# A selective-scan block with modulation and three small networks on one core: step sizes of batches 1 to 5 made in the first step, skip and residual carried by matmuls

## Chip, core and metric

One core of one Trainium2 chip runs the program. The metric is the device time of one execution in microseconds (us). Before the change three runs took 342.75 us in the median (341.14 to 343.56).

Engines: PE is TensorE (matmuls; PEld its weight loads), DVE VectorE, ACT ScalarE, POOL GpSimd, SP SyncE, which issues the DMAs. Each runs its own instructions in the order in which the program lists them; semaphores connect them.

## What is computed

Input x has 8 batches of 512 tokens with 128 channels, all in fp32. Cut to what matters:

```python
h = layernorm(x) * (1 + ca) + sa                      # ca, sa, ga, sb, cb, gb from c, per batch
xc, z = split(h @ W_in.T); xs = silu(conv3(xc))
dt = softplus(dt_param @ W_dt.T + b_dt) + 1e-5        # step size, from xs
B, Cp = xs @ W_B.T, xs @ W_Cp.T                       # 16 states each
s[n] = exp(-A[n] * dt) * s[n] + B[n] * dt * xs        # scan over the 512 tokens, n = 0..15
y = (Cp @ W_C.T) * sum_n s[n] + D_param * xs          # the second term is the skip
x2 = x + ga * (y @ W_out.T) * silu(z)
h2 = layernorm(x2) * (1 + cb) + sb
out = x2 + gb * (shared(h2) + expert_0_or_1(h2))      # three networks 128 -> 512 -> 128 with relu
```

## The kernel before

Channels lie on the 128 partitions and the tokens of one batch (512) along the free axis, so each state of each batch is one scan instruction on VectorE, 128 in all.

A prologue makes the first layer norm, the projections x and z, and the convolution for all eight batches. Then a loop of steps follows, one per batch i. In step i the 16 scans of batch i run; beside them batch j = i - 1 goes through its output and the second layer norm into the first tiles of its networks, and batch f = i - 2 through the rest of its networks. A network tile is a hidden matmul (`hidden`, L400), a relu on ScalarE (L616) and an output matmul (`output`, L409) that accumulates in one PSUM bank; a batch has 12 tiles. Five of them (`EARLY_TILES`) are done in step j + 1, seven in step j + 2. After the last scan a tail (`last_steps`) does what is left: seven tiles of batch 6, the output and the norm of batch 7, its 12 tiles.

The order of the work is written out by hand. Each engine has its own loop over the 16 places `s` of a step, and an `if` per operation says at which place it stands.

- ScalarE makes `decay` (L533, exp of the step size times -A) for each scan, at most three ahead (`A_RING`), and between the decays the relus, the square, logarithm and exponential of the norm (L592, L596, L600), the modulation to h2 (L608), the scaling of the finished net (L623), the copies of B (L500) and u (L525) and four instructions of the step size (L506, L510, L515, L519).
- VectorE runs the scans (L816), products of B and u for five pairs of states (L803), the step size sum (`dt_sum`, L769), two instructions that join C, state sum and skip (`combine`, L833 and L835), two for the residual (L840, L847), x_norm (L853) and the expert mask (L861).
- GpSimd runs the products of the other three pairs (L917), u (L926), seven adds of two states at once into `s_acc` (L937), the sum of its two halves (L943), the last residual out = net + x2 (L949) and the second expert's mask (L955).
- TensorE runs, per step, the C projection (L364), output projection (L368), centring (L372), variance (L380), B projection (L349), gate (L385), step size projection (L357) and 12 tiles. Step sizes and B of batch i + 2 are made in step i, and `dt_ring` holds two of them.
- SyncE stores B to memory (L201) and spreads its rows over the partitions (L210), pair by pair, one batch ahead, and stores the results (L214).

Places that set the waits in the text: a scan of a pair needs its product, its decay, and the `s_ring` slot four pairs back added up; `dt_log` is one buffer, so one step size at a time is in work; `misc` is one PSUM bank for step size, C, output, centring and gate.

## Time and profile before

| | us |
|---|---|
| median of 3 runs | 342.75 |
| profiled execution | 342.79 |
| its span on the core | 341.0 |
| PE busy (592 instructions) | 271.2 (80%) |
| DVE busy (348) | 259.8 (76%) |
| POOL busy (118) | 228.2 (67%) |
| ACT busy (347) | 216.2 (63%) |
| mean granted clock of TensorE | 0.91 |

The span is what the trace covers; the profiled execution took 1.8 us more than it. Busy time is the time in which an engine worked on an instruction; its instructions can overlap a little at their ends. A busy PE isn't PE at its peak. The trace tells for idle time which other engine ended it.

### The profile page before, as it was taken

To read this page: it belongs to the slowest core of one execution; us is meant where nothing else is said; L and a number is where in the kernel's file an instruction comes from. 1 tells how busy PE (TensorE), PEld (TensorE's weight loads), DVE (VectorE), ACT (ScalarE), POOL (GpSimd) and SP (SyncE) were. 2 spreads that over 40 slices of the span, in tenths; PEclk is the share of its full clock that TensorE was granted. 3 is DMA by queue.
4 is the path that set the end of the run, shared out by engine and by line. 5 is a ranking of instruction groups with operands and counts; after the bars stand their busy time and mean duration, and the time that the engine had idled before them with its cause. 6 is when DMAs were issued, how large, how long until landed. Compare 5 with 4: busy or idle time off the path is not lost.

```text
span 341.0 us, 2632 instructions
## 1 busy us (share of the span) xinstructions
PE 271.2 (80%) x592; PEld 109.7 (32%) x592; DVE 259.8 (76%) x348; ACT 216.2 (63%) x347; POOL 228.2 (67%) x118
## 2 busy tenths in 40 slices
PE   3799933004799969996999699699959995999995
PEld 3344400001144414432442244144414441443441
DVE  5594579999968998999899889978996998712000
ACT  1057996573558577858876886768676656534442
POOL 1412606999997799979979997998799877400100
PEclk9999995555569999999999999979987998999999
DMA  8946606744523326515441653154233000000000
GB/s 215 374 208 242 254 3 253 247 140 162 173 83 122 125 58 233 174 65 165 177 154 31 219 185 126 65 215 150 96 78 141 0 0 32 0 0 0 33 0 31
DMA packets 16048, 42.87 MB, mean 126 GB/s; under 512 B 1632, under 2 KB 6112, under 8 KB 15904
## 3 DMA queue, kind: packets, MB, share of 16 engines
q1 hardware_dynamic: 15744, 42.28, 36.5%
q10 hardware_dynamic: 288, 0.42, 0.4%
q8 instruction: 5, 0.08, 0.1%
q14 instruction: 11, 0.09, 0.1%
HBM read 40.34 MB, written 2.36 MB: 125 GB/s over the span
## 4 chain that ended last, share of the span: by engine, by line
PE 58%; ACT 18%; DVE 10%; issue 8%; POOL 2%; DMA 2%; SPq 1%; DVEq 0%; ACTq 0%; POOLq 0%
PE bank L400 22%; PE bank L409 20%; DVE s_ring L816 4%; PE bank L385 3%; PE bank L364 3%; ACT bank L533 2%; POOL s_acc L937 2%; ACT g_ring L616 2%; DMA wsq_sb<-in_wsq 2%; ACT h L608 2%; PE bank L372 2%; PE bank L368 2%; DVE bu_ring L803 2%; ACT net_sb L623 2%; DVE x_norm L853 1%
## 5 line engine op out<-in xcount | busy, mean ns | idle before, releaser
L816 DVE TENSOR_TENSOR_SCAN s_ring<-bank,bu_ring 128x512 f32<-128x512 f32 x128 | 152.2, 1213 | 19.0 <-ACT bank L533 18.5
L937 POOL TENSOR_TENSOR s_acc<-s_acc,s_ring 128x1024 f32<-128x1024 f32 x47 | 110.6, 2353 | 19.1 <-DVE s_ring L816 17.7
L616 ACT ACTIVATE g_ring<-bank,cols_sb 128x512 f32<-128x512 f32 x96 | 66.0, 688 | 67.2 <-PE bank L400 67.1
L400 PE MATMUL bank<-h,w_sb 128*128 128x512 f32 x192 | 102.9, 627 | 0.0
L409 PE MATMUL bank<-g_ring,w_sb 128*128 128x512 f32 x192 | 99.2, 602 | 0.0
L533 ACT ACTIVATE bank<-dt_ring,a_neg 128x512 f32<-128x512 f32 x128 | 87.4, 688 | 14.2 <-DVE s_ring L816 13.8
L917 POOL TENSOR_TENSOR bu_ring<-b_rep,u_two 128x1024 f32<-128x1024 f32 x24 | 56.6, 2360 | 0.1
L400 PEld LDWEIGHTS bank<-h,w_sb 128*128 128x128 f32 x192 | 38.7, 201 | 50.1 <-issue 48.9
L409 PEld LDWEIGHTS bank<-g_ring,w_sb 128*128 128x128 f32 x192 | 35.8, 193 | 51.5 <-issue 42.1
L803 DVE TENSOR_TENSOR bu_ring<-b_rep,bank 128x1024 f32<-128x1024 f32 x40 | 48.0, 1199 | 0.0
L937 POOL TENSOR_TENSOR s_acc<-s_ring 128x1024 f32<-128x1024 f32 x8 | 18.9, 2360 | 13.9 <-DVE s_ring L816 13.9
L949 POOL TENSOR_TENSOR out_sb<-net_sb,x_two 128x512 f32<-128x512 f32 x7 | 8.9, 1269 | 27.7 <-ACT net_sb L623 27.7
L385 PE MATMUL bank<-h,gate_rep 128*128 128x512 f32 x16 | 11.7, 822 | 19.4 <-ACT h L608 19.4
L364 PE MATMUL bank<-xs_all,m_c 128*128 128x512 f32 x16 | 9.7, 693 | 18.3 <-DVE dt_ring L769 18.3
L871 DVE TENSOR_TENSOR out_sb<-net_sb,x_two 128x512 f32<-128x512 f32 x1 | 0.7, 693 | 23.0 <-ACT net_sb L623 23.0
L911 POOL TENSOR_TENSOR a_rstd<-a_var,half_neg 128x8 f32<-128x8 f32 (+1 forms) x5 | 7.0, 1397 | 14.7 <-DVE a_var L715 14.7
L926 POOL TENSOR_TENSOR u_two<-dt_ring,xs_all 128x512 f32<-128x512 f32 x8 | 10.2, 1274 | 9.4 <-DVE dt_ring L769 9.4
L380 PE MATMUL bank<-sq,mean_mat 128*128 128x512 f32 x16 | 9.8, 700 | 4.8 <-ACT sq L592 4.8
L592 ACT ACTIVATE sq<-bank 128x512 f32<-128x512 f32 x8 | 4.8, 597 | 12.9 <-PE bank L372 12.9
L349 PE MATMUL bank<-xs_all,wsq_sb 128*16 128x512 f32 x14 | 8.4, 682 | 5.7 <-ACT b_sb L500 3.5
L357 PE MATMUL bank<-xs_all,m_dt 128*128 128x512 f32 x14 | 8.3, 678 | 4.7 <-DVE dt_ring L769 4.7
L474 ACT ACTIVATE zs_all<-bank,mod 128x512 f32<-128x512 f32 x8 | 6.1, 776 | 9.3 <-DVE b_gb L753 6.0
(97 smaller groups left out, 255.7 us busy)
## 6 DMA issues: line engine op xcount, KB each, us to landing
b_rep<-b_dram SPq DMA_DIRECT2D x64, 512.0 KB, 4.6
x_res<-in_xT SPq DMA_DIRECT2D x1, 2048.0 KB, 11.6
outT<-out_sb SPq DMA_DIRECT2D x8, 256.0 KB, 2.1
s_ring<-in_x SPq DMA_DIRECT2D x3, 512.0 KB, 8.0
w_sb<-in_w SPq DMA_DIRECT2D x2, 768.0 KB, 7.2
s_ring<-in_x SPq DMA_DIRECT2D x2, 256.0 KB, 4.0
wmod_sb<-in_wmod ACTq DMA_DIRECT2D x1, 384.0 KB, 3.8
b_dram<-b_sb SPq DMA_DIRECT2D x8, 32.0 KB, 3.9
```

What stands on the lines that cost most here:

```text
L364: nc.tensor.matmul(misc, m_c[:], seq(xs_all, j), start=True, stop=True).then_inc(c_mm, 1)
L380: nc.tensor.matmul(var_bank(j), mean_mat[:], sq2[:], start=True, stop=True).then_inc(var2_mm, 1)
L385: nc.tensor.matmul(misc, gate_rep[:], h2[:, 0], start=True, stop=True).then_inc(gate_mm, 1)
L400: nc.tensor.matmul(hidden_bank(n), w1_sb[:, e, m * 128:(m + 1) * 128], h2[:, e], start=True, stop=True).then_inc(hid_mm, 1)
L409: nc.tensor.matmul(net_out, w2_sb[:, e, m], g_ring[:, n % G_RING], start=(t == 0), stop=(t == TILES - 1)).then_inc(net_mm, 1)
L533: nc.scalar.activation(bank[:, q % A_RING, :], dt_ring[:, i % DT_RING], ACT.Exp, scale=a_neg[:, n:n + 1]).then_inc(decay_done, 1)
L616: nc.scalar.activation(g_ring[:, n % G_RING], hidden_bank(n), ACT.Relu, bias=col("b1", t)).then_inc(hid_done, 1)
L803: nc.vector.tensor_tensor(bu_ring[:, (GROUPS * i + g) % BU_RING], b_rep[:, g], u_ps.unsqueeze(1).to_broadcast([128, PAIR, T]), ALU.mult).t ...
L816: nc.vector.tensor_tensor_scan(s_ring[:, group % S_RING, n % PAIR], bank[:, q % A_RING, :], bu_ring[:, group % BU_RING, n % PAIR], 0.0, AL ...
L917: nc.gpsimd.tensor_tensor(bu_ring[:, (GROUPS * i + g) % BU_RING], b_rep[:, g], u_two[:, i % 2].unsqueeze(1).to_broadcast([128, PAIR, T]), ...
L926: nc.gpsimd.tensor_tensor(u_two[:, p % 2], dt_ring[:, p % DT_RING], seq(xs_all, p), ALU.mult).then_inc(u_done, 1)
L937: nc.gpsimd.tensor_tensor(s_acc[:], first, s_ring[:, (GROUPS * i + g) % S_RING], ALU.add).then_inc(added, 1)
```

## The change

The diff touches five things.

1. **Step sizes and B of batches 1 to 5 are made in step 0** instead of two steps ahead each, those of batches 6 and 7 in steps 1 and 2. `dt_all` holds all eight step sizes, and `dt_sum` no longer waits for a slot of it.
2. **The skip is a matmul.** GpSimd scales W_out by D_param once (`w_skip`). The output projection is then two matmuls that accumulate, `w_skip` by xs and `w_out` by y, and `combine` is one instruction.
3. **The last residual is a matmul.** GpSimd makes one diagonal matrix 1/gb per batch (`gb_diag`). The net's PSUM bank begins with that matrix by x2, and scaling by gb then gives out = x2 + gb * net; the result is written straight to `out_sb`, and the adds on GpSimd and VectorE go.
4. **The state sum ends otherwise.** GpSimd adds pairs 0 to 6 (six adds), sums the halves (`sum_pair`) and adds the two states of pair 7 one by one (`add_state`). After the last batch VectorE adds the very last state.
5. **New places.** A step has 32 places, a scan at each even one, and a table says where each operation stands. Six tiles of a batch instead of five are early. In the prologue loads, projections and silus change their order.

```diff
-ADDS = GROUPS - 1
+ADDS = GROUPS - 2
-EARLY_TILES = 5
+EARLY_TILES = 6
+PLACES = 2 * STATES
+AT = {"c": 31, "combine": 3, "o": 6, "x2": 7, "cen": 9, "sq": 8, "var": 11, "rstd": 10, "xn2": 14, "h2": 14,
...
+FIRST_DT_AT = {1: 0, 2: 7, 3: 16, 4: 21, 5: 26}
-DT_RING = 2
+FIRST_STEP = 5
...
-        dt_ring = sb("dt_ring", [128, DT_RING, T])
+        dt_all = sb("dt_all", [128, BATCH, T])
...
             def c_projection(j):
-                pe.wait_ge(dt_done, min(j + 3, BATCH))
+                pe.wait_ge(dt_done, min(j + FIRST_STEP + 1, BATCH))
...
             def out_projection(j):
                 pe.wait_ge(y_done, j + 1)
-                nc.tensor.matmul(misc, w_out, y_sb[:], start=True, stop=True).then_inc(o_mm, 1)
+                nc.tensor.matmul(misc, w_skip[:], seq(xs_all, j), start=True, stop=False)
+                nc.tensor.matmul(misc, w_out, y_sb[:], start=False, stop=True).then_inc(o_mm, 1)
...
             def output(b, t):
                 n = TILES * b + t
-                if t == 0 and b > 0:
-                    pe.wait_ge(net_scaled, b)
+                if t == 0:
+                    if b > 0:
+                        pe.wait_ge(out_done, b)
+                    nc.tensor.matmul(net_out, gb_diag[:, b], x2_two[:, b % 2], start=True, stop=False)
                 pe.wait_ge(hid_done, n + 1)
...
             def scale_net(f):
                 act.wait_ge(net_mm, TILES * f + TILES)
                 if f > 0:
-                    act.wait_ge(out_done, f)
-                nc.scalar.activation(net_sb[:], net_out, ACT.Identity, bias=b2_gb[:, f:f + 1],
-                                     scale=mod[:, 5, f:f + 1]).then_inc(net_scaled, 1)
+                    act.wait_ge(stored, 16 * f)
+                nc.scalar.activation(out_sb[:], net_out, ACT.Identity, bias=b2_gb[:, f:f + 1],
+                                     scale=mod[:, 5, f:f + 1]).then_inc(out_done, 1)
...
             def dt_sum(p, projected):
                 dve.wait_ge(dt_ln, p + 1)
                 dve.wait_ge(dt_relu, p + 1)
-                if p >= DT_RING:
-                    dve.wait_ge(decay_done, STATES * (p - DT_RING + 1))
-                    dve.wait_ge(u_done, p - DT_RING + 1)
...
             def last_sum():
-                i, g = LAST, GROUPS - 1
-                dve.wait_ge(scan_done, STATES * BATCH)
-                dve.wait_ge(added, ADDS * i + g - 1)
-                nc.vector.tensor_tensor(s_acc[:], s_acc[:], s_ring[:, (GROUPS * i + g) % S_RING],
-                                        ALU.add).then_inc(last_added, 1)
-                dve.wait_ge(last_added, 1)
-                nc.vector.tensor_tensor(s_sum[:], s_acc[:, 0], s_acc[:, 1], ALU.add).then_inc(sum_done, 1)
+                q = STATES * BATCH - 1
+                dve.wait_ge(scan_done, q + 1)
+                dve.wait_ge(sum_part, 2 * BATCH)
+                nc.vector.tensor_tensor(s_sum[:], s_sum[:], s_ring[:, (q // PAIR) % S_RING, PAIR - 1],
+                                        ALU.add).then_inc(sum_done, 1)
             def combine(j):
                 dve.wait_ge(c_mm, j + 1)
                 dve.wait_ge(sum_done, j + 1)
-                nc.vector.tensor_tensor(misc, misc, s_sum[:], ALU.mult).then_inc(cs_done, 1)
-                dve.wait_ge(cs_done, j + 1)
-                nc.vector.scalar_tensor_tensor(y_sb[:], seq(xs_all, j), col("d"), misc,
-                                               ALU.mult, ALU.add).then_inc(y_done, 1)
+                nc.vector.tensor_tensor(y_sb[:], misc, s_sum[:], ALU.mult).then_inc(y_done, 1)
...
             def sum_pair(i):
                 pool.wait_ge(added, ADDS * i + ADDS)
                 if i > 0:
-                    pool.wait_ge(cs_done, i)
-                nc.gpsimd.tensor_tensor(s_sum[:], s_acc[:, 0], s_acc[:, 1], ALU.add).then_inc(sum_done, 1)
-            def residual2(f):
...
+                    pool.wait_ge(y_done, i)
+                nc.gpsimd.tensor_tensor(s_sum[:], s_acc[:, 0], s_acc[:, 1], ALU.add).then_inc(sum_part, 1)
+            def add_state(i, k):
+                q = STATES * (i + 1) - PAIR + k
+                pool.wait_ge(sum_part, 2 * i + 1 + k)
+                pool.wait_ge(scan_done, q + 1)
+                nc.gpsimd.tensor_tensor(s_sum[:], s_sum[:], s_ring[:, (q // PAIR) % S_RING, k],
+                                        ALU.add).then_inc(sum_part if k == 0 else sum_done, 1)
...
+            def gate_diagonals():
+                pool.wait_ge(mod_done, 2)
+                pool.wait_ge(ld_ident, 16)
+                for b in range(BATCH):
+                    nc.gpsimd.tensor_tensor(gb_diag[:, b], ident_sb[:], gb_inv[:, b:b + 1].to_broadcast([128, 128]),
+                                            ALU.mult).then_inc(diag_set, 1)
```

What moves is told by the order of each engine's instructions. On TensorE, from the output projection of a batch to its first tiles, in a middle step (before: L368 output projection, L372 centring, L380 variance, L349 B projection, L385 gate, L400 and L409 the two matmuls of a tile):

```order
L368 MATMUL bank<-y_sb,wsq_sb 128x512
L400 MATMUL bank<-h,w_sb 128x512
L409 MATMUL bank<-g_ring,w_sb 128x512
L400 MATMUL bank<-h,w_sb 128x512
L409 MATMUL bank<-g_ring,w_sb 128x512 x2
L372 MATMUL bank<-x_two,cen 128x512
L380 MATMUL bank<-sq,mean_mat 128x512
L349 MATMUL bank<-xs_all,wsq_sb 16x512
L385 MATMUL bank<-h,gate_rep 128x512
```

The same stretch in the changed kernel (L389 and L390 output projection, L394 centring, L402 variance, L407 gate, L422 and L434 the matmuls of a tile, L431 the diagonal):

```order
L389 MATMUL bank<-xs_all,w_skip 128x512
L390 MATMUL bank<-y_sb,wsq_sb 128x512
L422 MATMUL bank<-h,w_sb 128x512
L434 MATMUL bank<-g_ring,w_sb 128x512
L394 MATMUL bank<-x_two,cen 128x512
L422 MATMUL bank<-h,w_sb 128x512
L434 MATMUL bank<-g_ring,w_sb 128x512
L402 MATMUL bank<-sq,mean_mat 128x512
L422 MATMUL bank<-h,w_sb 128x512
L434 MATMUL bank<-g_ring,w_sb 128x512 x2
L407 MATMUL bank<-h,gate_rep 128x512
```

One tile now stands ahead of the centring, one between centring and variance and one behind the variance; before, all rest tiles stood ahead of the centring and the B projection alone behind the variance.

On VectorE, the end of step 0 and the begin of step 1, first before (L803 product, L816 scan, L769 step size sum):

```order
L816 SCALAR_TENSOR_TENSOR s_ring<-bank,bu_ring 128x512
L769 SCALAR_TENSOR_TENSOR dt_ring<-dt_log,bank 128x512
L816 SCALAR_TENSOR_TENSOR s_ring<-bank,bu_ring 128x512 x2
L803 TENSOR_TENSOR bu_ring<-b_rep,bank 128x1024
L816 SCALAR_TENSOR_TENSOR s_ring<-bank,bu_ring 128x512 x2
L803 TENSOR_TENSOR bu_ring<-b_rep,bank 128x1024
L816 SCALAR_TENSOR_TENSOR s_ring<-bank,bu_ring 128x512 x6
L803 TENSOR_TENSOR bu_ring<-b_rep,bank 128x1024
L816 SCALAR_TENSOR_TENSOR s_ring<-bank,bu_ring 128x512 x2
```

then after (L829 product, L845 scan, L795 step size sum, L860 the combine):

```order
L829 TENSOR_TENSOR bu_ring<-b_rep,bank 128x1024
L845 SCALAR_TENSOR_TENSOR s_ring<-bank,bu_ring 128x512
L795 SCALAR_TENSOR_TENSOR dt_all<-dt_log,bank 128x512
L829 TENSOR_TENSOR bu_ring<-b_rep,bank 128x1024
L845 SCALAR_TENSOR_TENSOR s_ring<-bank,bu_ring 128x512 x3
L795 SCALAR_TENSOR_TENSOR dt_all<-dt_log,bank 128x512
L845 SCALAR_TENSOR_TENSOR s_ring<-bank,bu_ring 128x512 x2
L795 SCALAR_TENSOR_TENSOR dt_all<-dt_log,bank 128x512
L829 TENSOR_TENSOR bu_ring<-b_rep,bank 128x1024 x2
L845 SCALAR_TENSOR_TENSOR s_ring<-bank,bu_ring 128x512 x2
L860 TENSOR_TENSOR y_sb<-bank,s_sum 128x512
L845 SCALAR_TENSOR_TENSOR s_ring<-bank,bu_ring 128x512 x2
```

The third, fourth and fifth step size sums are seen, where before the whole step had one; the fifth stands at the very end of the step, ahead of the products and scans of batch 1. The combine, which before stood behind the fifth scan of a step, stands behind the second.

On GpSimd, from the adds at the end of a step to the first add of the next, first before (L937 add of two states, L955 second mask, L943 sum of the halves, L917 product, L926 u):

```order
L937 TENSOR_TENSOR s_acc<-s_acc,s_ring 128x1024 x2
L955 TENSOR_TENSOR h<-h 128x512
L937 TENSOR_TENSOR s_acc<-s_acc,s_ring 128x1024
L943 TENSOR_TENSOR s_sum<-s_acc 128x512
L917 TENSOR_TENSOR bu_ring<-b_rep,u_two 128x1024
L926 TENSOR_TENSOR u_two<-dt_ring,xs_all 128x512
L937 TENSOR_TENSOR s_acc<-s_ring 128x1024
```

then after (L951 add of two states, L958 sum of the halves, L964 add of one state, L931 product, L940 u):

```order
L971 TENSOR_TENSOR h<-h 128x512
L951 TENSOR_TENSOR s_acc<-s_acc,s_ring 128x1024
L931 TENSOR_TENSOR bu_ring<-b_rep,u_two 128x1024
L951 TENSOR_TENSOR s_acc<-s_acc,s_ring 128x1024 x2
L958 TENSOR_TENSOR s_sum<-s_acc 128x512
L964 TENSOR_TENSOR s_sum<-s_sum,s_ring 128x512 x2
L931 TENSOR_TENSOR bu_ring<-b_rep,u_two 128x1024
L940 TENSOR_TENSOR u_two<-dt_all,xs_all 128x512
L951 TENSOR_TENSOR s_acc<-s_ring 128x1024
```

The mask went ahead of the fourth add, and three instructions of one state's width close the sum instead of one.

## Rows read from the trace of the kernel before

**Rows 1.** The page, 40 equal slices of the span: TensorE's granted clock in tenths

```profile
PEclk9999995555569999999999999979987998999999
```

**Rows 2.** Busy time by stretch: length, engines (instructions), clock, DMA share, GB/s

```profile
47.53:70.51 22.98, 3.51 (x5) 0.61 (x4) 22.98 (x21) 15.85 (x26) 16.20 (x8) 0.59 0.54 186
70.51:101.89 31.38, 18.61 (x23) 5.76 (x24) 28.35 (x29) 16.51 (x27) 30.57 (x15) 0.54 0.46 151
101.89:133.70 31.81, 28.41 (x64) 11.26 (x63) 28.83 (x29) 24.11 (x40) 26.48 (x13) 1.00 0.38 125
133.70:165.05 31.35, 27.94 (x63) 11.07 (x62) 28.83 (x29) 23.72 (x40) 28.25 (x15) 1.00 0.44 144
...
196.40:229.12 32.72, 29.32 (x63) 11.65 (x62) 28.91 (x30) 23.81 (x40) 29.59 (x16) 0.95 0.45 154
229.12:262.85 33.73, 29.38 (x62) 11.92 (x61) 28.94 (x29) 23.28 (x39) 28.66 (x15) 0.90 0.37 117
...
294.25:341.00 46.75, 42.09 (x96) 17.45 (x94) 7.59 (x10) 18.44 (x27) 1.28 (x2) 1.00 0.03 12
```

**Rows 3.** Timeline of one step, PE and ACT: start, us, instruction [idle before, releaser]

```profile
154.24 1.13 PE L380 MATMUL bank<-sq,mean_mat 128*128 128x512 f32 x2 [0.69 <-ACT sq L592]
...
155.97 0.66 ACT L596 ACTIVATE bank<-bank,eps_col 128x512 f32<-128x512 f32 x1
...
158.02 0.81 ACT L608 ACTIVATE h<-x_norm,mod 128x512 f32<-128x512 f32 x1 [0.18 <-DVE x_norm L853]
...
158.88 1.12 PE L385 MATMUL bank<-h,gate_rep 128*128 128x512 f32 x2 [2.56 <-ACT h L608]
...
162.67 1.02 PE L400 MATMUL bank<-h,w_sb 128*128 128x512 f32 x2
...
163.53 1.02 PE L409 MATMUL bank<-g_ring,w_sb 128*128 128x512 f32 x2
```

**Rows 4.** Timeline of VectorE in the same step

```profile
140.36 0.67 DVE L769 SCALAR_TENSOR_TENSOR dt_ring<-dt_log,bank 128x512 f32<-128x512 f32 x1
...
143.34 0.67 DVE L833 TENSOR_TENSOR bank<-bank,s_sum 128x512 f32<-128x512 f32 x1
...
148.25 0.76 DVE L840 SCALAR_TENSOR_TENSOR bank<-bank,mod,zs_all 128x512 f32<-128x512 f32 x1
...
149.65 1.21 DVE L816 TENSOR_TENSOR_SCAN s_ring<-bank,bu_ring 128x512 f32<-128x512 f32 x1
```

**Rows 5.** Timeline of GpSimd in the same step

```profile
137.93 1.28 POOL L943 TENSOR_TENSOR s_sum<-s_acc 128x512 f32<-128x512 f32 x1
139.16 2.36 POOL L917 TENSOR_TENSOR bu_ring<-b_rep,u_two 128x1024 f32<-128x1024 f32 x1
141.48 1.27 POOL L926 TENSOR_TENSOR u_two<-dt_ring,xs_all 128x512 f32<-128x512 f32 x1
```

**Rows 6.** Timeline of step 0

```profile
52.77 0.67 ACT L506 ACTIVATE dt_log<-bank,cols_sb 128x512 f32<-128x512 f32 x1
...
55.19 2.12 ACT L533 ACTIVATE bank<-dt_ring,a_neg 128x512 f32<-128x512 f32 x3
...
57.22 2.07 PE L357 MATMUL bank<-xs_all,m_dt 128*128 128x512 f32 x2 [4.74 <-DVE dt_ring L769]
...
63.80 6.79 DVE L816 TENSOR_TENSOR_SCAN s_ring<-bank,bu_ring 128x512 f32<-128x512 f32 x6
```

**Rows 7.** DMA issues: line, operation, count, KB each, median us to landing

```profile
b_dram<-b_sb SPq DMA_DIRECT2D x8, 32.0 KB, 3.9
```

**Rows 8.** Timeline of GpSimd at the end of the prologue

```profile
34.04 1.28 POOL L926 TENSOR_TENSOR u_two<-dt_ring,xs_all 128x512 f32<-128x512 f32 x1 [6.62 <-DVE dt_ring L769]
```

**Rows 9.** Timeline of the tail

```profile
291.88 2.34 DVE L816 TENSOR_TENSOR_SCAN s_ring<-bank,bu_ring 128x512 f32<-128x512 f32 x2 [1.29 <-ACT bank L533]
...
294.25 1.22 DVE L825 TENSOR_TENSOR s_acc<-s_acc,s_ring 128x1024 f32<-128x1024 f32 x1
...
337.01 0.78 ACT L623 ACTIVATE net_sb<-bank,b_gb,mod 128x512 f32<-128x512 f32 x1 [1.22 <-PE bank L409]
```

More of the change, by code:

```diff
@@ L171, in var_bank, with places @@
             return bank[:, 4 if j < LAST else 0, :]
+        def places(name, n):
+            return range(AT[name], AT[name] + 2 * n, 2)
         def hidden_bank(n):
@@ new lines, in _ @@
+                    if s == AT["c"]:
+                        c_projection(i)
+                    if rest and s in places("late_tile", LATE_TILES):
+                        expert_tile(f, EARLY_TILES + places("late_tile", LATE_TILES).index(s))
+                    if mix and i + FIRST_STEP < BATCH and s == AT["b"]:
+                        b_projection(i + FIRST_STEP, f)
+                    if mix and s in places("tile", EARLY_TILES):
+                        expert_tile(j, places("tile", EARLY_TILES).index(s))
@@ L568, in _ @@
             silu_x(3)
+            silu_z(3)
             middle_tap(4)
-            silu_z(3)
             modulate(6)
@@ new lines, in _ @@
+                    if mix and s in places("relu", EARLY_TILES):
+                        relu(j, places("relu", EARLY_TILES).index(s))
+                    if i + 1 < BATCH and s == AT["u_copy"]:
+                        copy_u(i + 1)
+                    if mix and i + FIRST_STEP < BATCH and s == AT["dt_abs"]:
+                        dt_absolute(i + FIRST_STEP, misc)
+                    if mix and i + FIRST_STEP < BATCH and s == AT["dt_exp"]:
+                        dt_exponential(i + FIRST_STEP)
@@ new lines, in _ @@
+            for i in range(BATCH):
+                j, mix = i - 1, i > 0
+                for s in range(PLACES):
+                    for g in DVE_GROUPS:
+                        if s == MULT_AT[g]:
+                            multiply(i, g)
+                    if s % 2 == 0:
+                        scan(i, s // 2)
+                    if i == 0 and s - 5 in FIRST_DT_AT.values():
+                        dt_sum(list(FIRST_DT_AT.values()).index(s - 5) + 1, misc)
+                    if mix and s == AT["combine"]:
@@ L903, in _ @@
-            last_residual()
+                    if mix and i + FIRST_STEP < BATCH and s == AT["dt_sum"]:
+                        dt_sum(i + FIRST_STEP, misc)
+            last_sum()
+            combine(LAST)
+            residual1(LAST)
+            normalise2(LAST)
+            mask_first(LAST)
+            last_second()
         @block.gpsimd
```

256 lines of the change are left out of this document (117 added, 139 removed).

## Prediction

> **What bounds the kernel now.** Read first the busy times by stretch, cut where the scans of one batch end and those of the next begin [rows 2]. The first scan starts at 47.53 us; a first step (batch 0) of 22.98 us follows, seven steps of 31.4 to 33.7 us, and a tail of 46.75 us in which VectorE is busy 7.59 us and TensorE 42.09 us. In the undisturbed step (133.70 to 165.05) no engine is full: TensorE is busy 27.94 us of 31.35, VectorE 28.83, GpSimd 28.25. So a loop through several engines sets the step, and the timeline of one step says where.
>
> On TensorE matmuls follow each other every 0.86 us while it has work [rows 3]: the hidden matmul at 162.67, the output matmul at 163.53. A step has 31 (12 tiles of two, and seven single ones), so 26.7 us; the other 4.65 us are waits. Most stand in one place. The variance matmul waits 0.69 us, and the gate waits 2.56 us for h2. Between them runs a chain of ScalarE's logarithm and exponential, VectorE's product and ScalarE's modulation, 155.97 to 158.83, in the same rows. TensorE has nothing to put there, since the rest tiles all stand ahead of the centring. The page's clock line [rows 1] shows half clock (5 of 10, the lower of its two levels, 1.2 GHz) from about 51 to 94 us, where TensorE is nearly idle, and lower values behind 221 us: the steps of 32.72 and 33.73 us are the undisturbed one plus 1.37 and 2.38 us, at a mean granted clock of 0.95 and 0.90 [rows 2].
>
> **The change, part by part, for steps 3 to 7.** TensorE loses the B and the step size projection and gains the skip matmul and the diagonal matmul: again 31, 26.7 us. What changes is the place. One rest tile now stands between the output projection and the centring, one between centring and variance, one behind the variance. Walk it from the output projection at 0, which with the skip matmul ends at 1.7:
> - VectorE's two residual instructions (148.25 to 149.65 in the trace, 1.4 [rows 4]) end at 3.2; the tile between ends at 3.45, so the centring waits between 0 and 0.3.
> - The square hides under the next tile. The variance ends near 7.0. The last tile's second output waits for ScalarE, which does logarithm and exponential first (0.66 and about as much): about 0.4 lost.
> - In the trace the variance ends near 155.1 (154.24 and 0.86) and the gate starts at 158.88, 3.8 later; in the new order ScalarE also has a relu and two decays in that stretch. With 4.05 the gate starts at 11.05, while the tile ends at 9.9: 1.15 lost.
> - The diagonal matmul waits for the scaling of the net that stands behind h2, under two hidden matmuls: nothing. I add 0.15 for the bubbles between tiles.
>
> Sum 2.0 instead of 4.65, a step of 28.7 us. The ends: 26.7 (no wait) and 31.35 (all waits stay).
>
> The other engines have to fit. VectorE: 28.83 busy, less the step size sum and the first of two combine instructions (0.67 each [rows 4], some 1.3 together): 27.5. GpSimd: 28.25, less one add of two states (2.32) and the residual (1.23), plus two adds of one state (2 x 1.23), by the distance of the starts at 137.93, 139.16 and 141.48 [rows 5]: 27.2. One loop joins them: combine waits for the sum, which GpSimd makes in order behind adds and products. From the combine to the end of the sixth scan 6.6 us (0.7, four scans of 1.13, residual 1.4); from there eleven GpSimd instructions, seven of 2.32 and four of 1.23, 21.2 us, to the sum: 27.8 us. That is under 28.7, so I price it at nothing; without TensorE's wait it would be the bound. The combine now stands behind the second scan instead of the fifth, so it is the wait that the change adds: if the sum is late, the third scan and all of VectorE's queue stand behind it, and the output projection waits for them. The diagonal's wait for the scaled net holds only output matmuls.
>
> **Step 2** still has a B and a step size projection: 33 matmuls, 28.4 + 2.0 = 30.4 us against 31.81.
>
> **Step 1** has no rest tiles, and TensorE starts it at half clock. VectorE loses 0.7 us, but the output projection becomes two matmuls at half clock (2.07 the first, some 1.7 the second) inside the chain to the residual: about 1.7 us of wait more on VectorE, partly cancelled by the later gate. I take 31.4, as before; between 29 and 33.5.
>
> **Step 0.** Five step sizes instead of one are finished in it. VectorE's work: 16 scans and three products at 1.13 (six scans take 6.79 [rows 6]; products 1 and 2 come before the first scan), five sums at 0.6: 24.5 us. Each step size is a chain that one buffer keeps single: sum of the one before, projection (2.07 at half clock [rows 6]), four ScalarE instructions (52.77 to 55.19, 2.42), one decay between (0.63), sum: 5.2 us. The places give the first chain too little, because the first three decays precede it (1.35 us of wait), the second and third 0.15, the fourth 4.5 us of VectorE work (0.7), the fifth only the last two scans, 2.24 us (3.0). 24.5 + 5.2 = 29.7 against 22.98: 6.7 lost. At full clock the chain is 1.2 us shorter, which the fourth and fifth waits give back (0.7 and 1.2), and the step 27.8. If each B store also holds ScalarE (3.9 us median from issue to landing [rows 7], one buffer, four in series) it is up to 33. On SyncE's queue the stores of B 2 to 5 stand between batch 1's spreads, so its last three spreads wait for ScalarE's copies; their products are due half a step later or more: nothing.
>
> By the Trainium skill (TensorE: Matmul & The Clock Gate, Part 1, What's actually happening) TensorE's default is the lower of its two clocks and activity releases it. That agrees with the projection at 57.22 (2.07 us after 4.74 us of idling [rows 6]), and it speaks against this part of the change: five lone projections do not raise the clock. With the full clock the sum below would be 1.9 lower.
>
> **Prologue.** The loads, projections and silus change places; eight 128x128 products, a scaled weight and a reciprocal are added. The diagonals stand on GpSimd where it idles 6.62 us before the first u [rows 8]; by length (1.23 for 512, 2.32 for 1024) each is about 0.4, 3.6 us together: hidden. ScalarE is nearly full from 29 us on, and one silu of 0.6 moves into the hole before it: -0.6; between -2.5 and +2.
>
> **Tail.** One tile less (1.7). The sum's last part: VectorE's single 512 add replaces one of 1024 (1.22 [rows 9]) and one of 512, but waits for GpSimd's last three instructions; y comes equally late, and TensorE has tiles until then. Between variance and gate stands one tile instead of two, so TensorE idles some 2.3 us there; before it idled 0.62. Two matmuls more (1.7). The last residual (0.7 with its handover) goes, and the closing chain of scale, residual and store, 4.0 from the scale's start at 337.01 [rows 9], shrinks to 3.2. Counted through: 43 matmuls 36.9, waits 3.1, closing 3.2, and 1.4 from the last scan to the C projection's end: 44.6 against 46.75.
>
> **The sum.** 46.9 + 29.7 + 31.4 + 30.4 + 5 x 28.7 + 44.6 = 326.5. Of the 3.75 us of clock loss in steps 5 and 6 I keep half (1.85), since the idle stretch before the gate shrinks from 3.5 to about 1.2 us but not everywhere. With the 1.8 us that the profiled execution has outside its span (342.79 against 341.0): 330 us. The runs' median is 342.75, the same.
>
> **The rivals.**
> - *The waits move instead of going* (B). GpSimd or VectorE idles as long per step as now, 3.1 us (31.35 - 28.25) or 2.5 (31.35 - 28.83). For: everything on GpSimd and ScalarE still runs in a fixed order behind scans and matmuls. Then a step is 30.0 to 30.3, six steps 9 us more: 339. Against: the walk finds no decay late.
> - *Better than forecast* (C). Step 0 keeps the full clock (-1.9), no clock is lost later (-1.85), the GpSimd loop of 27.8 sets steps 3 to 7 (-4.5) and step 2 gains 0.6: 321. Against: the half clock of [rows 1] in the same place.
> - *Slower* (D): ScalarE's queue. Six relus of early tiles, one more than now, stand between decays, each waits for TensorE, and a decay behind a waiting relu stops the scan. Steps 2 to 7 must take less than (342.8 - 156.2) / 6 = 31.1 us for the change to gain, 156.2 being the rest of the sum; that is 3.6 us of VectorE idling over 27.5. At the idling of step 6 (33.73 - 28.94 = 4.8 [rows 2]) they take 32.3 each: 350. Against: undisturbed steps idle 2.5, and the places keep each decay two scans ahead of its use.
>
> The Trainium skill (TensorE: Matmul & The Clock Gate, Part 1, Architectural detail) says ScalarE's queue is strictly first in, first out; the trace agrees, a scan at 291.88 idles 1.29 us for such a decay [rows 9].
>
> **How the numbers follow.** Forecast 0.58, B 0.20, C 0.12, D 0.10. A change of 1% (3.4 us) is about what a measurement of this kernel can tell from none: faster means under 339.3. Forecast and C lie there, and half of B: 0.80. The other half of B, and D at a price just past its break-even: 0.13. Slower, above 346: the rest of D, 0.07. The range reaches to C and just past B: 321 to 340.
>
> **What would show it.** Right: steps 3 to 7 near 28.7 in the stretches, the gate's wait on TensorE near 1.2, step 0 near 29.7 with its longest VectorE wait before the fifth step size sum, GpSimd's idle under 1.5 a step. Wrong: steps above 30; VectorE waiting for decays more than 2 us a step; the combine waiting for GpSimd; a step 0 above 33; half clock in steps 3 to 7.

## The result, and the profile after

The changed kernel takes 328.96 us in the median of 4 runs (327.24 to 331.03), the kernel before 341.94 in four runs (339.19 to 343.56): a ratio of 0.963, 95% interval 0.953 to 0.973. It is faster; 330 us was forecast, with a range of 321 to 340. The profiled execution took 330.59 us with a span of 328.8; it is one of the two longer of the four (the shorter two took 327.24 and 327.33), so all that follows from its trace describes a long one.

First the page of the changed kernel: busy time by engine, and the granted clock in 40 slices.

```profile
PE 284.8 (87%) x624; PEld 114.0 (35%) x624; DVE 251.2 (76%) x339; ACT 217.8 (66%) x347; POOL 226.7 (69%) x129
...
PEclk9999997555557999999999999999999999999999
```

TensorE has more to do and stands still less. The clock is at its lower level from about 57 us into step 1, and never again; before it fell again behind 221 us [rows 1].

Then the stretches, cut as [rows 2]: steps 0 to 7 and the tail (length; busy time of PE, PEld, DVE, ACT, POOL with instructions; clock; DMA share; GB/s).

```profile
47.28:77.23 29.95, 14.84 (x17) 2.50 (x16) 24.73 (x25) 25.80 (x44) 22.70 (x12) 0.62 0.45 146
77.23:109.99 32.76, 25.86 (x38) 8.89 (x39) 28.05 (x28) 18.32 (x30) 24.72 (x13) 0.62 0.43 145
109.99:139.89 29.90, 29.65 (x67) 11.86 (x66) 27.63 (x28) 23.78 (x40) 25.69 (x14) 1.00 0.45 148
139.89:168.92 29.03, 27.98 (x65) 11.66 (x64) 27.16 (x27) 21.80 (x35) 26.66 (x15) 1.00 0.45 155
168.92:197.93 29.01, 27.84 (x64) 11.37 (x63) 27.05 (x28) 21.47 (x35) 27.23 (x15) 1.00 0.44 153
197.93:226.92 28.99, 27.83 (x64) 11.36 (x63) 27.04 (x28) 21.47 (x35) 27.22 (x15) 1.00 0.43 155
226.92:255.89 28.97, 27.83 (x64) 11.36 (x63) 27.03 (x27) 21.46 (x35) 27.17 (x15) 1.00 0.41 140
255.89:284.96 29.07, 27.91 (x64) 11.44 (x63) 27.12 (x27) 20.51 (x33) 25.07 (x13) 1.00 0.03 10
284.96:328.80 43.84, 39.29 (x90) 16.20 (x88) 4.92 (x8) 16.83 (x25) 3.01 (x3) 1.00 0.03 12
```

Against [rows 2] the span's 12.2 us come out as: start of the scans -0.25 (47.28 against 47.53), step 0 +6.97, step 1 +1.38, step 2 -1.91, steps 3 to 7 together -15.48 (160.55 to 145.07), tail -2.91. What step 0 pays is about half of what steps 3 to 7 bring.

Now one step (step 5, from 197.93) by engine. TensorE's timeline, to set beside [rows 3] (start, us, instruction, idle before and its releaser):

```profile
211.08 1.10 PE L402 MATMUL bank<-sq,mean_mat 128*128 128x512 f32 x2
...
214.14 1.12 PE L434 MATMUL bank<-g_ring,w_sb 128*128 128x512 f32 x2 [0.24 <-ACT g_ring L640]
216.06 1.12 PE L407 MATMUL bank<-h,gate_rep 128*128 128x512 f32 x2 [0.79 <-ACT h L632]
```

The variance no longer waits 0.69 us, and the gate's wait has fallen from 2.56 to 0.79 us: the late tiles fill the chain. Then VectorE and GpSimd in the same step:

```profile
203.86 0.69 DVE L860 TENSOR_TENSOR y_sb<-bank,s_sum 128x512 f32<-128x512 f32 x1 [1.36 <-POOL s_sum L964]
...
214.80 2.34 DVE L845 TENSOR_TENSOR_SCAN s_ring<-bank,bu_ring 128x512 f32<-128x512 f32 x2 [0.44 <-ACT bank L557]
```

```profile
199.80 1.27 POOL L958 TENSOR_TENSOR s_sum<-s_acc 128x512 f32<-128x512 f32 x1
201.15 2.61 POOL L964 TENSOR_TENSOR s_sum<-s_sum,s_ring 128x512 f32<-128x512 f32 x2
...
210.50 2.36 POOL L951 TENSOR_TENSOR s_acc<-s_acc,s_ring 128x1024 f32<-128x1024 f32 x1 [0.89 <-DVE s_ring L845]
...
217.99 1.27 POOL L971 TENSOR_TENSOR h<-h 128x512 f32<-128x512 f32 x1 [0.51 <-DVE h L885]
```

VectorE stands 1.36 us at the combine, because GpSimd's sum is late. This is the loop that the prediction counted to 27.8 us and priced at nothing. Followed here it takes the whole 29.0: from the combine (203.86) to the add behind the sixth scan (210.50) 6.64 us, and 22.34 from there to the next combine (232.84), with 0.51 of waiting for VectorE's mask in it. The waits of VectorE by cause (total, times, longest) say the same for the whole run:

```profile
DVE y_sb L860 <- POOL s_sum L964: 6.2, 5, 1.4
...
DVE dt_all L795 <- ACT dt_log L543: 5.2, 3, 3.1
...
DVE s_ring L845 <- ACT bank L557: 4.6, 9, 0.9
```

Late decays hold scans for 4.6 us in all: the rival D has not come. Last, VectorE in steps 0 and 1, where the change costs:

```profile
70.59 0.69 DVE L795 SCALAR_TENSOR_TENSOR dt_all<-dt_log,bank 128x512 f32<-128x512 f32 x1 [0.85 <-ACT dt_log L543]
...
76.62 0.69 DVE L795 SCALAR_TENSOR_TENSOR dt_all<-dt_log,bank 128x512 f32<-128x512 f32 x1 [3.10 <-ACT dt_log L543]
...
86.28 0.76 DVE L864 SCALAR_TENSOR_TENSOR bank<-bank,mod,zs_all 128x512 f32<-128x512 f32 x1 [1.63 <-PE bank L390]
...
94.01 0.69 DVE L877 TENSOR_TENSOR x_norm<-bank,rstd_sb 128x512 f32<-128x512 f32 x1 [0.65 <-ACT rstd_sb L624]
...
98.07 0.69 DVE L885 SCALAR_TENSOR_TENSOR h<-bank,h 128x512 f32<-128x512 f32 x1 [1.04 <-PE bank L407]
...
106.65 1.23 DVE L845 TENSOR_TENSOR_SCAN s_ring<-bank,bu_ring 128x512 f32<-128x512 f32 x1 [0.93 <-ACT bank L557]
```

The fifth step size sum waits longest, 3.10 us. Step 1 meets a half-clock TensorE at every station of its chain.

### The profile page after: what moved, and what is told of

Same layout as the page of the kernel before. It is cut to its first block, busy times and chain, and to the rows that moved or that the text cites. A ratio compares the mean times of both kernels' runs of the same rounds, so it can differ in the third digit from the quotient of the medians.

```text
span 328.8 us, 2690 instructions
## 1 busy us (share of the span) xinstructions
PE 284.8 (87%) x624; PEld 114.0 (35%) x624; DVE 251.2 (76%) x339; ACT 217.8 (66%) x347; POOL 226.7 (69%) x129
## 4 chain that ended last, share of the span: by engine, by line
PE 50%; DVE 16%; ACT 15%; issue 9%; POOL 6%; DMA 2%; SPq 1%; DVEq 0%; ACTq 0%; POOLq 0%
PE bank L422 14%; PE bank L434 13%; DVE s_ring L845 8%; DVE bu_ring L829 4%; POOL s_acc L951 4%; ACT bank L557 3%; PE bank L378 3%; PE bank L407 3%; PE bank L402 3%; PE bank L389 3%; PE bank L394 2%; DMA wlow_sb<-in_wlow 2%; PE bank L390 2%; POOL s_sum L964 2%; ACT bank L620 1%
## 5 line engine op out<-in xcount | busy, mean ns | idle before, releaser
L845 DVE TENSOR_TENSOR_SCAN s_ring<-bank,bu_ring 128x512 f32<-128x512 f32 x128 | 148.7, 1206 | 4.9 <-ACT bank L557 4.6
L951 POOL TENSOR_TENSOR s_acc<-s_acc,s_ring 128x1024 f32<-128x1024 f32 x40 | 94.2, 2356 | 13.9 <-DVE s_ring L845 12.4
L434 PE MATMUL bank<-g_ring,w_sb 128*128 128x512 f32 x192 | 98.7, 596 | 1.5 <-ACT g_ring L640 1.5
L422 PE MATMUL bank<-h,w_sb 128*128 128x512 f32 x192 | 98.3, 599 | 0.0
L557 ACT ACTIVATE bank<-dt_all,a_neg 128x512 f32<-128x512 f32 x128 | 85.8, 685 | 17.1 <-DVE s_ring L845 17.0
L640 ACT ACTIVATE g_ring<-bank,cols_sb 128x512 f32<-128x512 f32 x96 | 65.6, 684 | 46.8 <-PE bank L422 46.7
L931 POOL TENSOR_TENSOR bu_ring<-b_rep,u_two 128x1024 f32<-128x1024 f32 x24 | 56.4, 2353 | 0.1
L422 PEld LDWEIGHTS bank<-h,w_sb 128*128 128x128 f32 x192 | 37.1, 193 | 47.0 <-issue 45.6
L434 PEld LDWEIGHTS bank<-g_ring,w_sb 128*128 128x128 f32 x192 | 35.8, 190 | 50.0 <-issue 39.9
L829 DVE TENSOR_TENSOR bu_ring<-b_rep,bank 128x1024 f32<-128x1024 f32 x40 | 47.5, 1204 | 0.0
L951 POOL TENSOR_TENSOR s_acc<-s_ring 128x1024 f32<-128x1024 f32 x8 | 18.8, 2350 | 18.2 <-DVE s_ring L845 18.2
L964 POOL TENSOR_TENSOR s_sum<-s_sum,s_ring 128x512 f32<-128x512 f32 x15 | 19.0, 1267 | 1.2
L378 PE MATMUL bank<-xs_all,m_dt 128*128 128x512 f32 x14 | 12.2, 970 | 8.2 <-DVE dt_all L795 6.0
L407 PE MATMUL bank<-h,gate_rep 128*128 128x512 f32 x16 | 10.0, 707 | 6.7 <-ACT h L632 6.7
L752 DVE TENSOR_SCALAR s_ring<-s_ring,a_mean,a_rstd 128x128 f32<-128x128 f32 x32 | 9.6, 365 | 6.7 <-POOL a_rstd L925 6.7
L389 PE MATMUL bank<-xs_all,w_skip 128*128 128x512 f32 x16 | 9.7, 694 | 3.5 <-DVE y_sb L860 3.0
L385 PE MATMUL bank<-xs_all,m_c 128*128 128x512 f32 x16 | 9.2, 661 | 4.0 <-DVE dt_all L795 4.0
L971 POOL TENSOR_TENSOR h<-h 128x512 f32<-128x512 f32 x7 | 8.9, 1272 | 5.0 <-DVE h L885 5.0
L394 PE MATMUL bank<-x_two,cen 128*128 128x512 f32 x16 | 10.0, 707 | 1.6 <-DVE x_two L871 1.6
```

The costliest lines, as they stand in the source:

```text
L378: nc.tensor.matmul(misc, m_dt[:], seq(xs_all, p), start=True, stop=True).then_inc(dt_mm, 1)
L389: nc.tensor.matmul(misc, w_skip[:], seq(xs_all, j), start=True, stop=False)
L407: nc.tensor.matmul(misc, gate_rep[:], h2[:, 0], start=True, stop=True).then_inc(gate_mm, 1)
L422: nc.tensor.matmul(hidden_bank(n), w1_sb[:, e, m * 128:(m + 1) * 128], h2[:, e], start=True, stop=True).then_inc(hid_mm, 1)
L434: nc.tensor.matmul(net_out, w2_sb[:, e, m], g_ring[:, n % G_RING], start=False, stop=(t == TILES - 1)).then_inc(net_mm, 1)
L557: nc.scalar.activation(bank[:, q % A_RING, :], dt_all[:, i], ACT.Exp, scale=a_neg[:, n:n + 1]).then_inc(decay_done, 1)
```

## The experiments

Two theories for steps 3 to 7. **G**: the GpSimd loop sets them at 29.0 us. **T**: TensorE's 31 matmuls and its waits set them, as forecast, and the loop lies below. The ratios are all to the kernel before. One step stands for steps 4 to 7 (cut at the ends of the last scans; 28.98 to 29.01 in the changed kernel).

**One more GpSimd add, one more matmul, one wait less.** The first run has an extra add, the second a doubled C projection, the third moves the mask:

```diff
+                nc.gpsimd.tensor_tensor(spare[:], s_acc[:, 0], s_acc[:, 1], ALU.add)
```

```diff
+                nc.tensor.matmul(misc, m_c[:], seq(xs_all, j), start=True, stop=True)
```

```diff
-"second": 20
+"second": 21
```

> One more add of 512 on GpSimd per step, into a buffer that nobody reads, just ahead of the sum of the two halves. Theory G: steps 3 to 7 lengthen by the whole add, 1.25 us each, to 30.2; with the steps before and the tail 6 to 8 us more (about 336). Theory T: the loop of 27.8 has room for it, 27.8 + 1.25 = 29.05, steps 3 to 7 stay within 0.1 of 29.0.

> The C projection is done twice on TensorE, one more matmul of 0.86 us per step. Theory T: steps 3 to 7 lengthen by 0.8 to 0.9 us to 29.9, 5 to 7 us in all. Theory G: TensorE has 1.17 us of idle time in a step of 29.0 and takes it up, steps 3 to 7 stay within 0.3 of 29.0, at most 2 us in all.

> The second expert's mask on GpSimd stands behind the add of pair 4 instead of ahead of it. Theory G (the GpSimd loop from combine through six scans and eleven GpSimd instructions to the sum sets steps 3 to 7 at 29.0 us): the 0.51 us that GpSimd idles there for VectorE's mask goes, steps 3 to 7 fall to about 28.5, in all some 2.5 us less than the changed kernel (about 326). Theory T (TensorE's 31 matmuls and its waits set the step, the GpSimd loop lies under it, as the prediction had it): steps 3 to 7 stay at 29.0, no gain.

Measured: the add 336.56 us (ratio 0.987, 0.979 to 0.995); the matmul 328.99 (0.966, 0.959 to 0.974); the mask 327.13 (0.960, 0.951 to 0.968). The step in each, in that order:

```profile
197.80:228.01 30.21, 27.84 (x64) 11.36 (x63) 27.04 (x28) 21.46 (x35) 28.44 (x16) 1.00 0.43 147
```

```profile
194.41:223.82 29.41, 28.36 (x66) 11.82 (x65) 27.14 (x27) 21.43 (x35) 27.21 (x15) 1.00 0.42 151
```

```profile
197.08:225.71 28.63, 27.58 (x64) 11.36 (x63) 27.04 (x28) 21.46 (x35) 27.23 (x15) 1.00 0.45 156
```

GpSimd's add lengthens each step by all of its 1.2 us, and taking its wait for the mask away shortens each by 0.37. So GpSimd's loop sets these steps: G. The matmul costs 0.42, less than T's 0.86 and a little more than the 0.3 that G had allowed it, so TensorE is close behind. With the matmul the step is TensorE's own (the output projection starts at 201.59, 0.86 behind the tile before it, and waits for no sum), and without it TensorE would need 29.41 - 0.86 = 28.55, an estimate. The mask's 0.51 gives only 0.37, to 28.63, just above that. The doubled matmul also did something unforeseen in step 1, below.

**Combine one scan later**, to fill VectorE's 1.36 us. The first run moves VectorE's places alone, the second ScalarE's with them (and the mask as above):

```diff
-"combine": 3, "x2": 7, "xn2": 14, "mask": 18
+"combine": 5, "x2": 9, "xn2": 16, "mask": 20
```

```diff
-"late_relu": 1, "sq": 8, "rstd": 10, "h2": 14, "scale": 15, "second": 20
+"late_relu": 3, "sq": 10, "rstd": 12, "h2": 16, "scale": 17, "second": 21
```

> On VectorE combine, residual, x_norm and the first mask each stand one scan later. Theory G: the 1.36 us for which VectorE waits at combine take in a scan of 1.13, the loop is that much shorter, and steps 3 to 7 fall from 29.0 to between 27.9 (the loop alone) and 28.4 (TensorE, busy 27.84, with half a us of waits): 3 to 5 us less than the changed kernel. Theory T: they stay at 28.7 to 29.0, 0 to 1.5 us less.

> Combine, residual, x_norm and the first mask stand one scan later as in the run e1_combine_later, but ScalarE's late relus, square, logarithm, h2 and scaling too, so that each decay keeps its distance ahead of them; GpSimd's second mask stands behind the add of pair 4. If the loss of that run was decays standing behind ScalarE's waiting square and modulation: the loss goes, and by theory G steps 3 to 7 take 27.9 to 28.4, 3 to 5 us less than the changed kernel (about 325). If it came from the later combine itself (the output projection and all of TensorE's chain later): steps stay above 30, the time above 336.

Measured: 349.01 us (1.024, 1.015 to 1.032) and 332.10 (0.980, 0.978 to 0.982). The first expectation missed by over 20 us. In the first run VectorE waits for decays and GpSimd for VectorE's mask:

```profile
DVE s_ring L845 <- ACT bank L557: 22.8, 23, 2.3
...
POOL h L971 <- DVE h L885: 30.5, 7, 4.8
```

That is 22.8 us against 4.6, and 30.5 against 5.0. The decays stand behind relus that wait 65.2 us in all for their tiles, against 46.7, and behind h2, which now waits 9.7 us for x_norm: rival D, met by one place. But the loss runs through GpSimd's loop, as before. In one step (combines at 182.00 and 213.76, the first 1.38 us late because of the sum) it stands at the mask:

```profile
192.94 1.22 DVE L845 TENSOR_TENSOR_SCAN s_ring<-bank,bu_ring 128x512 f32<-128x512 f32 x1 [2.02 <-ACT bank L557]
```

```profile
198.91 1.28 POOL L971 TENSOR_TENSOR h<-h 128x512 f32<-128x512 f32 x1 [4.05 <-DVE h L885]
```

From the combine to GpSimd's mask it is 16.91 us, against 14.13 in the changed kernel (203.86 to 217.99). These 2.78 us are a product that now stands between the two on VectorE (1.2) and a decay's wait of 2.02 instead of 0.44. So the late decay is rather more than half of it, and the mask, which GpSimd still does ahead of the add of pair 4, passes all of it on to the sum. The second run moves both, ScalarE's places and GpSimd's mask, and doesn't tell them apart. In it steps 4 to 7 take

```profile
199.90:228.46 28.56, 27.51 (x64) 11.45 (x63) 27.16 (x28) 21.19 (x35) 27.26 (x15) 1.00 0.43 163
```

28.56 us each: the later combine itself does no harm there, and the floor that the doubled matmul pointed at, 28.55, is TensorE's, for its output projection now follows the tile before it at once (207.48 behind 206.62) and no longer waits for the sum. The whole kernel is slower than the changed one all the same, and neither time expected (about 325, or above 336) came: step 2 went from 29.90 to 33.74 us and the tail from 43.84 to 44.79. In step 2 the gate waits 1.99 us for h2, the next hidden matmul and the step size projection behind it take 1.69 and 1.91 us at half clock, and scans wait for decays. The longest such wait is 1.68 us at 135.86; its decay stands behind a relu that waited 1.50 us for that hidden matmul and a step size instruction that waited 1.02 for that projection. The step:

```profile
108.58:142.32 33.74, 31.27 (x67) 12.36 (x67) 28.08 (x29) 23.93 (x40) 27.43 (x15) 0.95 0.37 134
```

**The norm chain behind the last late tile.**

```diff
-"cen": 9, "sq": 8, "var": 11, "rstd": 10, "xn2": 14, "h2": 14, "gate": 15, "mask": 18, "second": 20
+"cen": 13, "sq": 12, "var": 13, "rstd": 13, "xn2": 17, "h2": 17, "gate": 18, "mask": 20, "second": 21
```

> Centring and all behind it (square, variance, logarithm, x_norm, h2, gate, masks) stand behind the last rest tile, so that no tile is left to fill the second norm's chain. If the fill is what the new places bring: TensorE idles some 3 us more between variance and gate, and steps 2 to 7 grow from 29 to 31 to 32, 10 to 17 us in all (about 342, the time before the change). If the GpSimd loop alone sets the steps: TensorE has 1.2 us of room, at most 1 us per step and 6 in all.

Measured: 361.62 us (1.060, 1.050 to 1.070), 33 us more than the changed kernel where 10 to 17 were expected. One step and its gate on TensorE:

```profile
212.20:246.57 34.37, 29.71 (x64) 12.48 (x63) 27.50 (x28) 21.32 (x35) 27.02 (x15) 0.90 0.38 130
```

```profile
234.49 2.08 PE L407 MATMUL bank<-h,gate_rep 128*128 128x512 f32 x2 [3.97 <-ACT h L632]
236.36 3.35 PE L422 MATMUL bank<-h,w_sb 128*128 128x512 f32 x4
```

The gate waits 3.97 us, and behind that wait the clock is at half: the gate takes 2.08 us instead of 1.12, the next two hidden matmuls 3.35 instead of 1.88. Longer wait (3.18) and half clock (0.96 + 1.47) make 5.6 us, which is about the 5.4 by which the step has grown. In the kernel before the gate of step 6 looked the same:

```profile
254.37 2.07 PE L385 MATMUL bank<-h,gate_rep 128*128 128x512 f32 x2 [3.51 <-ACT h L608]
```

Step 6 lost 2.38 us against the undisturbed step [rows 2] there. So the tiles that fill the chain bring two things, the shorter wait and a clock that does not fall behind it.

**Skip and residual undone, one at a time.** The skip is VectorE's second combine instruction again; the residual is GpSimd's add again (VectorE's for the last batch):

```diff
-                nc.tensor.matmul(misc, w_skip[:], seq(xs_all, j), start=True, stop=False)
...
+                nc.vector.scalar_tensor_tensor(y_sb[:], seq(xs_all, j), col("d"), misc,
+                                               ALU.mult, ALU.add).then_inc(y_done, 1)
```

```diff
-                    nc.tensor.matmul(net_out, gb_diag[:, b], x2_two[:, b % 2], start=True, stop=False)
...
+                nc.gpsimd.tensor_tensor(out_sb[:], net_sb[:], x2_two[:, f % 2], ALU.add).then_inc(out_done, 1)
```

> The skip is VectorE's second combine instruction again, and the output projection one matmul. Theory G (the GpSimd loop sets steps 3 to 7): the second instruction, 0.6 us, stands in the loop between combine and the sixth scan, so these steps grow to 29.6, 3 us in all, while step 1 loses a matmul of 1.9 at half clock in its wait and is some 1.3 shorter: 1.5 to 3 us more than the changed kernel. Theory T (TensorE): 0.86 us less per step, 3 to 5 us less than the changed kernel.

> The last residual is an add of GpSimd again (of VectorE for the last batch), and TensorE's diagonal matmul goes. Theory G: GpSimd's loop takes in the add, 1.25 us in each of steps 2 to 7, as the extra add did (30.2), and the tail grows by some 0.5 to 1 us: 7 to 8 us more than the changed kernel (about 336). Theory T: TensorE has 0.86 us less to do, steps 3 to 7 stay or fall to 28.2.

Measured: 331.66 us (0.980, 0.975 to 0.985), as theory G had it, and 343.78 (1.009, 1.005 to 1.013), 8 us above what G had. The step, skip undone and then residual undone:

```profile
197.28:227.06 29.78, 27.05 (x62) 10.97 (x61) 27.79 (x28) 21.45 (x35) 27.23 (x15) 1.00 0.43 150
```

```profile
201.07:232.36 31.29, 27.48 (x61) 10.82 (x60) 27.04 (x28) 21.33 (x35) 28.45 (x16) 1.00 0.41 143
```

The skip's matmul saves 0.8 us per step, the residual's 2.3: the add itself (1.2) and a wait that it had in GpSimd's queue for ScalarE's scaling (1.58, which the expectation had left out), less the mask's wait (0.51), which is gone here:

```profile
222.11 1.28 POOL L983 TENSOR_TENSOR out_sb<-net_sb,x_two 128x512 f32<-128x512 f32 x1 [1.58 <-ACT net_sb L647]
```

Steps 3 to 7 take 31.2 to 32.8 us, and the whole gain is gone, though TensorE has less to do. The two matmuls save time by taking work off the engines of the loop. How much the residual's saves hangs on the place where its add stood; no other place was tried.

**Step 0: fewer step sizes in it, and a TensorE that does not idle.** The second edit gives TensorE a matmul per scan of step 0, with a result that nobody reads:

```diff
-FIRST_DT_AT = {1: 0, 2: 7, 3: 16, 4: 21, 5: 26}
+FIRST_DT_AT = {1: 0, 2: 7, 3: 16}
...
-FIRST_STEP = 5
+FIRST_STEP = 3
```

```diff
+                    if i == 0 and s % 2 == 0:
+                        if s > 0:
+                            pe.wait_ge(scan_done, s // 2)
+                        nc.tensor.matmul(net_out, w_xc, seq(xs_all, 0), start=True, stop=True)
```

> Step sizes and B of batches 1 to 3 alone are made in step 0, those of 4 to 7 three ahead in steps 1 to 4. By the prediction's terms step 0 loses the two last sums with their waits (0.85 + 3.1 + 2 x 0.6 = 5.2 us), and steps 3 and 4 get what step 2 has over them now (29.9 - 29.0 = 0.9 each): 3.4 us less than the changed kernel (about 325.5). If fewer lone matmuls in step 0 let the clock fall earlier or rise later: some 1 to 2 us of that are given back in step 1.

> TensorE gets one matmul of 512 columns at every scan of step 0, into the bank of the networks, which nobody reads then: work for nothing that keeps it from idling. Theory K (the half clock of steps 0 and 1 is what step 1 has lost against the forecast): the granted clock is full from about 60 us on, each step size chain of step 0 is some 1.0 us shorter, so step 0 loses 1 to 2 us, and step 1 falls from 32.8 to 28 to 30; 4 to 7 us less than the changed kernel (about 323). Theory L (the lengths of steps 0 and 1 come from the chains through ScalarE and VectorE, whatever the clock): at most 2 us less, or more time, since the projections stand behind the extra matmuls.

Measured: 326.05 us (0.957, 0.950 to 0.964) and 326.10 (0.957, 0.950 to 0.964); spans 325.6 and 324.2 against 328.8. The first came as expected: step 0 takes 24.74 us, 5.2 less, and steps 3 to 5 take 29.6 to 29.7, 1.4 us more in all. So the step sizes of batches 4 and 5 cost more in step 0 than they save later. Steps 0 and 1 of the second:

```profile
47.51:76.31 28.80, 24.36 (x49) 6.66 (x48) 24.65 (x24) 25.76 (x44) 21.62 (x11) 1.00 0.42 141
76.31:105.44 29.13, 21.20 (x38) 7.16 (x39) 27.43 (x28) 18.37 (x30) 24.11 (x13) 0.82 0.53 174
```

At full clock step 0 is 1.15 us shorter, and step 1 (0.82 instead of 0.62) 3.63; the clock falls again in it, once the extra matmuls have ended. By these profiles theory K holds (the half clock is what the two steps lose), with 4.8 us at the low end of its 4 to 7. The medians show less, 326.10 against 328.96, which lies between K and L, because the changed kernel's profile is one of its longer executions. What the half clock costs in the shorter ones is open. The run with the doubled C projection shows the same from the other side. Its step 1, with one matmul more, was 5.4 us shorter than the changed kernel's:

```profile
77.05:104.45 27.40, 21.93 (x40) 7.54 (x41) 27.33 (x28) 18.36 (x30) 23.00 (x12) 0.86 0.49 170
```

**The gains together.** Three step sizes in step 0, the mask moved, matmuls for nothing in step 0 and before the output projection, centring and gate of step 1:

```diff
+                    if i == 0 and s % 2 == 0 or i == 1 and s in (2, 4, 5, 9, 15):
+                        if i == 1 and s < 5 or i == 0 and s > 0:
+                            pe.wait_ge(scan_done, STATES * i + s // 2)
+                        nc.tensor.matmul(net_out, w_xc, seq(xs_all, 0), start=True, stop=True)
```

> Three gains together: step sizes of batches 1 to 3 alone in step 0, the second mask behind the add of pair 4, and matmuls for nothing on TensorE in step 0 and ahead of the output projection, the centring and the gate of step 1. If they add up: -3.2, -1.5 (steps 3 and 4 hold 33 matmuls now and gain little) and -3.5 (with step 1 at full clock from its start), a span of 320.6 and a time of 322. If step 0 no longer has a wait that the clock shortens and step 1 keeps its length through VectorE and ScalarE: 324 to 326.

Measured: 321.62 us (0.950, 0.947 to 0.953), span 319.4, as expected. Steps 0 to 2:

```profile
46.03:71.32 25.29, 20.95 (x38) 6.24 (x38) 23.36 (x23) 19.99 (x33) 18.27 (x9) 0.90 0.51 190
71.32:100.01 28.69, 24.80 (x52) 9.05 (x51) 27.42 (x29) 18.50 (x30) 27.28 (x15) 0.97 0.42 148
100.01:129.70 29.69, 29.43 (x67) 11.85 (x66) 27.73 (x28) 23.97 (x39) 28.05 (x15) 1.00 0.41 152
```

This is the fastest kernel of the study. A last run moved ScalarE's h2 ahead of one more decay:

```diff
-"h2": 14
+"h2": 13
```

> The kernel of e3_best with ScalarE's modulation to h2 ahead of one more decay, right when x_norm is done. If TensorE with its wait for h2 sets the steps that hold 33 matmuls (2 to 5, 29.7 us each), they lose the decay's 0.6 us to 29.1, while steps 6 and 7, set by the GpSimd loop, stay at 28.6: 2.4 us less than e3_best, a span of 317. If the later decay makes the tenth scan wait as long as TensorE gains: steps 2 to 5 stay above 29.5 and the time within 1 us of e3_best.

Measured: 322.95 us (0.947, 0.942 to 0.952), span 320.2: no gain. Steps 2 to 5 stay at 29.5 to 29.7. They hold a B projection, which already stands in the wait ahead of the gate; TensorE is full there (29.43 of 29.69 in the last row above). I had read the gate's wait in a step without that projection.

## Why the prediction was right, and where not

- **Steps 3 to 7.** Forecast 28.7 by TensorE; measured 29.0 by the GpSimd loop. TensorE's walk was good: the floor of 28.56 was shown by two runs, and its waits lie near those of the walk (gate 0.79 and its handover for 1.15, last output 0.24 for 0.4). What failed is the sentence "That is under 28.7, so I price it at nothing": the loop is 29.0, not 27.8, and so the forecast named the wrong bound. That it still came within 0.3 us is luck: the two chains happen to lie 0.4 us apart. The 6.6 us to the sixth scan were right. The eleven instructions were put at 21.2 and take 22.34: 0.51 is the wait for the mask, which the walk left out, the rest handovers between adds that need each other (199.80 to 201.15 is 1.35 for an instruction put at 1.23). Cost: 0.3 us a step.
- **The new wait.** The combine behind the second scan was named as the wait that the change adds, and it is the largest of VectorE's in the loop. "The combine waiting for GpSimd" also stands among the prediction's own signs of being wrong, and GpSimd's idle time, 1.8 us a step, is above the 1.5 that it named as a sign of being right. Its other signs of being right came: steps near 28.7, a short gate's wait (0.79 for 1.2), step 0 and its longest wait. No other of its signs of being wrong did.
- **Step 0.** Forecast 29.7, measured 29.95, with waits of 0.85 and 3.10 for 0.7 and 3.0. The chain through one buffer was counted well, since both its parts stood in [rows 6]. The B stores held nothing; they landed faster than those of [rows 7]:

```profile
b_dram<-b_sb SPq DMA_DIRECT2D x8, 32.0 KB, 1.6
```

- **Step 1.** Forecast 31.4, measured 32.76. The residual's wait of 1.63 is the 1.7 forecast. What failed is "partly cancelled by the later gate", put at 1.0: the waits behind it are 3.02 us in all (x_norm 0.65, mask 1.04, decays 0.93 and 0.40), and in the kernel before they were as long, 2.97, though spread otherwise:

```profile
95.52 0.69 DVE L861 SCALAR_TENSOR_TENSOR h<-bank,h 128x512 f32<-128x512 f32 x1 [0.77 <-PE bank L385]
...
98.62 1.22 DVE L816 TENSOR_TENSOR_SCAN s_ring<-bank,bu_ring 128x512 f32<-128x512 f32 x1 [1.29 <-ACT bank L533]
100.75 1.22 DVE L816 TENSOR_TENSOR_SCAN s_ring<-bank,bu_ring 128x512 f32<-128x512 f32 x1 [0.91 <-ACT bank L533]
```

  So all its waits together grew by 1.68. And VectorE's work fell by 0.3 us (28.35 to 28.05), not by 0.7; the step grew by 1.68 - 0.30 = 1.38.
- **Step 2 and the start of the scans.** Forecast 30.4 and 46.9, measured 29.90 and 47.28.
- **Clock.** Half of the 3.75 us lost in steps 5 and 6 was kept in the sum; none came. That 1.85 too much and the 2.3 too little of the other terms (326.5 against a span of 328.8) nearly cancel, which is why the total lies within 0.6 us of the profiled execution (and 1.0 above the median of the runs). That is luck, and it flatters the sum.
- **Tail.** Forecast 44.6, measured 43.84. VectorE's last add waits for GpSimd as foreseen, under TensorE's tiles, and the gate waits 1.24 us, some 1.4 with its handover, not 2.3:

```profile
288.23 0.69 DVE L854 TENSOR_TENSOR s_sum<-s_sum,s_ring 128x512 f32<-128x512 f32 x1 [3.26 <-POOL s_sum L964]
```

```profile
299.99 1.12 PE L407 MATMUL bank<-h,gate_rep 128*128 128x512 f32 x2 [1.24 <-ACT h L632]
```

- **Rivals.** B came in small part: GpSimd and VectorE idle 1.8 and 1.95 us a step instead of 3.1 and 2.5, and 1.36 of VectorE's is a wait that has moved to the combine. Of C two terms came, no clock lost later and, nearly, a shorter step 2. D did not come, but the run with the later combine shows how near it was: one place brought 18 us of waiting for decays.

Not separated by a run: the new end of the state sum alone, and the prologue's new order alone, whose whole difference is 0.25 us at the first scan.

## What to carry to other kernels

In a loop through several engines count each engine's own chain with the handovers and waits in it, not by instruction lengths alone: here the two chains lay 0.4 us apart, TensorE had the highest busy share, and GpSimd's chain set the step. Work is best moved from the engines on the loop to one that waits, even if that one is the busiest by share. And where a matmul engine is nearly idle ahead of a dense part, look at its granted clock: work for nothing can be worth its place.
